# Expert lists in two sections: batches 0 to 6, then batch 7

**Trace summary.** One profiled execution on the slowest core, in us unless ns is written; L12 is line 12 of the kernel. 1 busy time (PEld: TensorE's weight loads), 2 busy tenths in 40 slices (PEclk: granted clock), 3 DMA queues, 4 the chain that ended last, 5 costly groups with the idle time before them and its releaser, 6 DMA issues.

```text
span 1575.3 us, 31231 instructions
## 1 busy us (share of the span) xinstructions
PE 1241.0 (79%) x8928; PEld 697.9 (44%) x8929; DVE 1122.1 (71%) x3220; ACT 858.4 (54%) x1940; POOL 505.0 (32%) x465
## 2 busy tenths in 40 slices
PE   2498897898888649887787778687878798729996
PEld 1244454454454349887222323232323232229996
DVE  5666876867867346886887878688888778445675
ACT  0055554554555417776275757466666666605774
POOL 3200322223122235754322242424241401133554
PEclk9899998999999769999799999898999999959999
DMA  3232112022020213223113021212111110022343
GB/s 117 100 123 78 49 61 88 22 78 92 27 77 16 82 42 81 84 65 112 55 66 91 17 91 30 83 40 61 60 56 52 55 53 15 8 90 67 101 123 99
DMA packets 96272, 106.73 MB, mean 68 GB/s; under 512 B 15192, under 2 KB 82016, under 8 KB 95949
## 3 DMA queue, kind: packets, MB, share of 16 engines
q1 hardware_dynamic: 85112, 82.53, 17.2%
q0 software_dynamic: 8704, 17.06, 3.3%
q10 hardware_dynamic: 2304, 5.28, 1.0%
HBM read 57.27 MB, written 48.07 MB: 67 GB/s over the span
## 4 chain that ended last, share of the span: by engine, by line
PE 50%; DVE 20%; issue 10%; ACT 9%; DMA 5%; SPq 3%; POOL 2%; ACTq 0%; DVEq 0%; POOLq 0%
PE ps L1549 8%; PE ps L1730 8%; PE ps L1533 7%; PE ps L1743 7%; PE ps L1515 7%; DVE negmax L1292 6%; ACT shared L772 4%; PE ps L1575 2%; DMA stacks<-maxparts 2%; PE ps L1636 2%; SPq L520 1%; PE ps L1518 1%; DVE xn L972 1%; ACT oT L780 1%; PE ps L1536 1%
## 5 line engine op out<-in xcount | busy, mean ns | idle before, releaser
L772 ACT ACTIVATE shared<-ps 128x512 f32<-128x512 f32 (+3 forms) x1024 | 500.9, 519 | 432.6 <-PE ps L1533 216.4
L1292 DVE TENSOR_REDUCE negmax<-ps 128x1 f32<-128x512 f32 (+3 forms) x864 | 549.6, 664 | 200.5 <-PE ps L1518 115.4
L1533 PE MATMUL ps<-stacks 128*128 128x512 bf16 (+3 forms) x1024 | 355.8, 359 | 87.7 <-ACT shared L772 58.8
L1515 PE MATMUL ps<-stacks 128*128 128x512 bf16 (+3 forms) x1024 | 343.9, 361 | 86.9 <-DVE negmax L1292 60.3
L1549 PE MATMUL ps<-shared,vones 128*16 128x512 f32 (+3 forms) x2048 | 241.1, 544 | 4.8 <-ACT oT L780 1.3
L1515 PEld LDWEIGHTS ps<-stacks 128*128 128x128 bf16 x1024 | 102.4, 101 | 291.1 <-DVE negmax L1292 199.9
L1533 PEld LDWEIGHTS ps<-stacks 128*128 128x128 bf16 x1024 | 101.2, 99 | 258.1 <-ACT shared L772 192.8
L680 POOL DMA_INDIRECT expert_lists<-rec_out,slots x128 | 124.5, 973 | 243.6 <-DVE rec_out L1258 208.6
L729 POOL DMA_INDIRECT expert_rows<-shared,row_ids x144 | 144.2, 1001 | 159.2 <-DVE shared L1432 134.9
L632 POOL TENSOR_TENSOR rstd<-var_eps,neghalf 128x4 f32<-128x4 f32 x32 | 33.0, 1034 | 291.1 <-DVE var_eps L969 281.5
L1536 PE MATMUL ps<-cbf 128*128 128x128 bf16 x512 | 109.3, 223 | 0.0
(11 more groups left out here) (205 smaller groups left out, 1800.2 us busy)
## 6 DMA issues: line engine op xcount, KB each, us to landing
part_blocks<-parts SPq DMA_DIRECT2D x96, 144.0 KB
stacks<-part_blocks SPq DMA_DIRECT2D x64, 216.0 KB
part_blocks<-parts SPq DMA_DIRECT2D x96, 128.0 KB
stacks<-part_blocks SPq DMA_DIRECT2D x64, 192.0 KB
shared<-expert_lists SPq DMA_DIRECT2D x144, 66.0 KB, 1.9
shared<-in_wstream ACTq DMA_DIRECT2D x16, 322.0 KB, 5.6
ystage<-expert_rows SPq DMA_DIRECT2D x16, 256.0 KB
stacks<-expert_rows SPq DMA_DIRECT2D x16, 256.0 KB
```

The costliest lines, as they stand in the source:

```text
L772: nc.scalar.activation(probs[:, quad % 4, h, 0:w], ps[:, SBANKS + i % EBANKS, 0:w], ACT.Exp, scale=SCALE).then_inc(s["exp_done"], 1)
L1292: nc.vector.tensor_reduce(negmax[:, half, :].rearrange("p (g t q) -> p g t q", g=2, q=NT)[:, g, h0:h0 + nh, q], ps[:, i % SBANKS, 0:nh * w ...
L1515: mm = nc.tensor.matmul(ps[:, i % SBANKS, o:o + w], qstacks[odd][:, first_tile(g) + h, q * P:(q + 1) * P], kstacks[odd][:, first_head(g) + ...
L1533: mm = nc.tensor.matmul(st[:, 0:S - q0], kstacks[odd][:, first_head(g) + h, kt * P:(kt + 1) * P], qstacks[odd][:, first_tile(g) + h, q0:S] ...
```

**Starting point.**

| | before |
|---|---|
| median time | 1574.54 us |
| profiled execution: its own time, its span | 1577.17 us, 1575.3 us |
| granted TensorE clock, mean over the span | 0.924 of full |
| TensorE busy | 1241.0 us (79%) |
| VectorE busy | 1122.1 us (71%) |
| ScalarE busy | 858.4 us (54%) |
| GpSimd busy | 505.0 us (32%) |
| HBM traffic | 67 GB/s over the span |

**Computes.**

```python
x = x + attn_a(layernorm(x))          # 16 heads of 8
x = x + ffn(layernorm(x))
x = x + attn_b(layernorm(x))          # 16 heads of 8
x = x + ffn(layernorm(x))

def ffn(x):                           # 4096 tokens, 8 experts, 128 -> 512 -> 128
    probs = softmax(x @ router_w.T)
    top_w, top_idx = top_k(probs, 2)
    top_w = top_w / (sum(top_w) + 1e-9)
    y = relu(x @ w1[e].T + b1[e]) @ w2[e].T + b2[e]
    return sum over the two chosen experts of top_w * y
```

**Patch.** The records of batches 0 to 6 form a first section of each list, with at most 64 tiles; those of batch 7 a second one, with at most 16, so that a layer has 80 tiles. The table of the first section is made before batch 7's attention ends, and the first tiles start after its last weighted sum. Batch 7's POST, its scatter in two parts and the table of the second section are woven into the tiles at places given by LATE. The first eight weights are loaded by SyncE with the tiles' records, not by ScalarE. To free what POST still uses, the hidden rows, one copied weight and the PSUM banks of the tiles move: the first half of the hidden layer has one bank in place of two. Two small DMAs put back the rows of the stack that the hidden rows overwrite. POST of batch 6 is placed earlier (END_PLACE), and EARLY and LAST have new places. The loops over tiles are unrolled.

```diff
-TILES = TOK * TOPK // P + E
+FIRST_TILES = (B - 1) * S * TOPK // P + E
+MORE_TILES = S * TOPK // P + E
+TILES = FIRST_TILES + MORE_TILES
...
+LATE = {
+    "pool": {"rstd2": 9, "scatter0": 27, "scatter1": 31},
+    "dve": {"oT0": 1, "oT1": 2, "oT2": 3, "oT3": 4, "oproj": 8, "rstd2": 12, "logits": 15, "rexp": 20, "rank": 22,
+            "count": 26, "numbered": 30, "coded": 34},
+    "act": {"onormT": 7, "norm2T": 14, "rec": 14, "rexp": 19},
+    "pe": {"oT0": 1, "oT1": 2, "oT2": 3, "oT3": 4, "onormT": 6, "oproj": 8, "norm2T": 13, "logits": 15, "rank": 20,
+           "number": 29, "code": 33}}
+LAST = {"load": [28, 36, 44, 52, 60, 68, 76], "add": [32, 40, 48, 56, 64, 72, 79], "store": [39, 47, 55, 63, 70, 78]}
...
             def experts(n):                                    # SyncE
-                sp.wait_ge(att["ab"[n]]["scattered"], B * NT * TOPK * 16)
...
+                sp.wait_ge(s["scattered"], (B - 1) * NT * TOPK * 16)
+                sp.wait_ge(s["pv_ready"], 2 * QUADS * B + 4)
+                for tile in range(ROUND):
+                    load(tile, LIST * tile)
+                    sp.dma_start(wbuf[:, tile, :], a["wstream"][tile * P:(tile + 1) * P, :]).then_inc(f["loaded"][tile], 16)
+                for tile in range(ROUND, TILES):
+                    if tile == ROUND:
+                        sp.wait_ge(f["table"], 2 * n + 1)
+                    if tile == FIRST_TILES:
+                        sp.wait_ge(f["table"], 2 * n + 2)
+                        sp.wait_ge(s["scattered"], B * NT * TOPK * 16)
...
             def attention(ph):                                 # TensorE
...
+                number_tiles("ab".index(ph))
                 weighted_sum(ph, B - 1, 2 * QUADS - 1)
-                for name in POST:
-                    side(ph, name, B)
...
+                def up(tile):
+                    pe.wait_ge(f["xT_copied"], done + tile + 1)
+                    if done + tile:
+                        pe.wait_ge(f["h_copied0"], done + tile)
...
+                pe.wait_ge(att[ph]["o_copied"], GROUPS * B + 1)
+                code_tiles(n)
+                rows(0)
+                for tile in range(TILES):
+                    up(tile)
+                    if tile + 1 < TILES:
+                        rows(tile + 1)
+                    if tile:
+                        down(tile - 1)
+                    for name in late_at("pe", tile):
+                        if name == "number":
+                            number_more(n)
+                        elif name == "code":
+                            code_more(n)
+                        else:
+                            side(ph, name, B)
                     for name, c in early_at("pe", tile) if n == 0 else ():
...
```

More of the change, by code:

```diff
@@ L145, in batch_order @@
     names += (PREP[ph] + PREP_END[ph] if following >= 2 else []) + (NORM[ph] if following >= 3 else [])
-    at = [(PLACE[ph][name] - half, name) for name in names if half <= PLACE[ph][name] < half + 1]
+    place = PLACE[ph] if following else END_PLACE
+    at = [(place[name] - half, name) for name in names if half <= place[name] < half + 1]
     return order(ph, eng, True, following >= 1 or not half, at)
@@ L189, in build_program @@
         above, span = const[:, C_ABOVE:C_ABOVE + 2], const[:, C_SPAN:C_SPAN + 2]
-        tile_no = const[:, C_TILE:C_TILE + TILES]
-        cbf = sb("cbf", [P, 6, P], BF16)
-        ident_bf, mask_s, mask_t, before, ones_bf, codes = (cbf[:, i, :] for i in range(6))
+        more, code, expert_no = (const[:, at:at + n] for at, n in ((C_MORE, 1), (C_CODE, 2), (C_EXPERT, 1)))
+        tile_no = const[:, C_TILE:C_TILE + FIRST_TILES]
+        cbf = sb("cbf", [P, 5, P], BF16)
+        ident_bf, mask_s, mask_t, before, ones_bf = (cbf[:, i, :] for i in range(5))
         half = sb("half", [P, NT * 2 * H])
@@ L254, in build_program @@
         lay = sb("lay", [P, B + 1, E])
-        fill = sb("fill", [P, 6])
+        fill = sb("fill", [P, 16])
+        fill_i = sb("fill_i", [P, 2], I32)
         counted = sb("counted", [P, B + 1])
[L257 to L261, removed]
+        taken = sb("taken", [P, 2, B + 1])
+        ahead = sb("ahead", [P, 2, B])
+        filled = sb("filled", [P, 2, 2, B], BF16)
+        filled2 = sb("filled2", [P, 1], BF16)
+        chosen = sb("chosen", [P, 2, FIRST_TILES], BF16)
+        picked = sb("picked", [P, 2, 4, FIRST_TILES], BF16)
+        late_rows = sb("late_rows", [P, FIRST_TILES])
         tile_f = sb("tile_f", [P, TILES])
@@ L290, in build_program @@
         post_bank = ps[:, SBANKS + EBANKS + 1, :]
[L291 removed]
+        outT = xT_bank = ps[:, SBANKS + EBANKS, :]
+        Y_BANK = 3
         def by_tile(bank, w):
@@ L347, in early_at, with late_at @@
             return [name for name, at in EARLY[eng].items() if at == tile]
+        def late_at(eng, tile):
+            return [name for name, at in LATE[eng].items() if at == tile]
         def last_at(what, tile):
@@ L356, in batch_written @@
             for k in range(4):
-                eng.wait_ge(f["scattered"][k], 16 * (n * TILES + min(E * (c + 2), TILES)) // 4)
+                eng.wait_ge(f["scattered"][k], 16 * (n * TILES + (TILES if c == B - 1 else E * (c + 2))) // 4)
         def plain(eng):
@@ L545, in attention @@
                     write_parts(ph, 1, False)
+                    for par in range(2):
+                        r, end = HEADROWS * par + MAXROW + 3, HEADROWS * (par + 1)
+                        sp.dma_start(qstacks[1][r:end, :, :], kstacks[1][r:end, 0:8, :]).then_inc(first["ready"], 16)
+                    sp.wait_ge(first["ready"], 9 * 16)
                     stack(ph, 1, 1, 0, True)
@@ L555, in experts, with load @@
             def experts(n):
-                r0 = n * ROUNDS
-                sp.wait_ge(att["ab"[n]]["scattered"], B * NT * TOPK * 16)
[L559 to L574, removed]
+                s = att["ab"[n]]
+                def load(tile, row):
+                    sp.dma_start(rec_in[:, tile % ROUND, :], list_dram[ds(row, P), :]).then_inc(f["loaded"][tile % ROUND], 16)
+                sp.wait_ge(s["scattered"], (B - 1) * NT * TOPK * 16)
[9 more added lines that the diff above has]
+                        sp.wait_ge(s["scattered"], B * NT * TOPK * 16)
+                    row = sp.value_load(tile_tab[0:1, 1, tile:tile + 1], min_val=0, max_val=NO_LIST)
+                    sp.wait_ge(f["y_copied"], n * TILES + tile - ROUND + 1)
+                    load(tile, row)
                     for name, c in early_at("sp", tile) if n == 0 else ():
@@ L610, in _ @@
             experts(1)
[L611 to L614, removed]
+            load_last(B - 1)
+            for c in range(len(LAST["store"]), B):
+                store(c)
             sp.wait_ge(last["stored"], 16 * B)
@@ L659, in sinh_series @@
                     chain.link(nc.gpsimd.tensor_scalar(ser, ser, k, None, ALU.add))
-                plain(pool)
-                chain.mark(nc.gpsimd.tensor_scalar(em_small[:], u, 1.0, None, ALU.is_lt))
-                chain.end()
+                if part != 0:
+                    plain(pool)
+                    chain.mark(nc.gpsimd.tensor_scalar(em_small[:], u, 1.0, None, ALU.is_lt))
+                    chain.end()
             def log_roots(c):
@@ L677, in scatter_entries @@
                 plain(pool)
-                for t in range(NT):
+                for t in tiles:
                     for k in range(TOPK):
@@ L722, in experts, with scatter @@
             def experts(n):
[L723 to L727, removed]
+                ph = "ab"[n]
+                def scatter(tile):
+                    k = tile % 4
+                    pool.wait_ge(f["id_ready"], n * TILES + tile + 1)
+                    pool.wait_ge(f["y_copied"], n * TILES + tile + 1)
                     plain(pool)
                     nc.gpsimd.indirect_dma_start(
[L730 to L738, removed]
+                        y_dram[:, :], IndirectOffsetOnAxis(row_ids[:, k:k + 1], 0), yrow[:, k, :], None,
+                        bounds_check=TOPK * TOK - 1, oob_is_err=False).then_inc(f["scattered"][k], 16)
+                for tile in range(TILES):
+                    scatter(tile)
+                    for name in late_at("pool", tile):
+                        if name == "rstd2":
+                            rstd_of(ph, 1, B - 1, "norm2_var", "norm2_rstd")
+                        if name == "scatter0":
+                            scatter_entries(ph, B - 1, range(0, 2))
+                        if name == "scatter1":
+                            scatter_entries(ph, B - 1, range(2, NT))
+                    for name, c in early_at("pool", tile) if n == 0 else ():
                         if name == "rows":
@@ L908, in experts @@
-                for k in range(ROUND):
-                    relu(0, k, True)
-                    rows((k + 1) // ROUND, (k + 1) % ROUND)
-                    if k + 2 == ROUND:
-                        act.wait_ge(f["table"], n + 1)
```

(222 more changed lines are left out.)

261 lines of the change are left out of this document (161 added, 100 removed), and 13 rows, old and new, of the table EARLY.

**After the run.** Run time went down by 0.98%.

The changed kernel takes 1562.63 us (median of six runs, 1558.39 to 1564.15), against 1580.13 us for the kernel before (median of six runs, 1572.74 to 1581.19). The ratio over these runs is 0.9902 (95% interval 0.9886 to 0.9919): faster by 1.0%, some 15 us; the two medians differ by 17.5. The forecast was 1548 us, a gain of 26 on the 1574.54 us that were known then.

What follows compares the result with a forecast made beforehand. Both expert stages were taken to end on TensorE, with a gap ahead of the tiles. Per layer 34.5 us less 15.6 and 6 made 13, 26 in both, from 1574.54 to 1548 us; range 1530 to 1565 for 8 in 10.

Steps and rivals of the forecast that it cites:

- The expert stages: Both layers' expert stages, with the gap ahead of them: a net gain of 13 us per layer, 26 in both.
- 34.5 us of gap: Between the last weighted sum and first expert matmul: about 34.5 us go per layer, some 6 us stay.
- eight more tiles: In each layer's expert stage: tiles rise from 72 to 80, costing 8 times 1.95 or 15.6 us.
- the woven matmuls: Batch 7's matmuls among the tiles: 12.00 us at half clock become about 6 us at full clock.
- one premise: Ahead of the tiles: the first eight tiles need only lists scattered before attention ends, and their weights.
- The warning of in-order hand-offs: Some 14 routing hand-offs each holding the tiles: 27 us instead of 6 per layer, near 1590 us; slower: 0.07.
- attention b was counted at nothing: Layer b's preparation among the first layer's tiles: later places may recover or lose some of 6.95 us; counted as nothing.
- 6.95 us wait for the next lists: First layer, at 727.72 us: loads of the next lists held the chain for 6.95 us; no change counted.
- The end: End of the kernel: gains about a microsecond, since only one batch's rows are left to load there.

**Why the prediction was right in sign and too large.**

**The main cause of the gain.** Batch 7's routing (its projection, norm, logits and ranks), its scatter and the table of tiles used to stand in one piece between attention and the experts: from the last weighted sum to the first expert matmul 43.2 us in the first layer (the forecast read 41, from a transpose 2.2 us after that sum) and 40.1 in the second, with TensorE busy 12.00 of 42 us in the first, at a granted clock of 0.50 of full. The change hides this work under the first tiles, and the gaps are 7.0 and 4.2 us. With the routing alone put back ahead of the tiles, and all else as changed, the second layer's gap was 24.3 us and the kernel took 1586.13 us, a ratio of 1.005 to the kernel before instead of 0.9902: weaving the routing is worth some 23 us, more than the whole net gain. The other 16 us of that gap (40.1 less 24.3) went with the scatter, the second table and the order of the loads; no run takes these apart.

**The expert stages: right in sum, partly by luck.** The forecast took about 34.5 us of gap away from each layer, put in 15.6 us for eight more tiles and 6 us for the woven matmuls, and came to 13 us a layer. The traces show 12.6 in the first layer and 13.6 in the second. The gap gave 35.9 us in the second layer (40.1 less 4.2). In the first it gave 36.2, though one premise failed there: the lists of the first tiles were to be scattered before attention ends, and batch 6's landed 2.7 us after it. The tiles with the routing took 22.3 us more in the second layer (166.5 against 144.2), where 15.6 and 6 make 21.6. That match is partly luck. The tiles became cheaper, 1.89 us each instead of 1.95, which the forecast did not foresee; by an estimate from these figures 80 tiles then cost only some 11 us more than 72 did, and the routing, with the idle time it brings, also some 11, near twice the 6 that were forecast for it. The loop over the tiles is unrolled in the diff, and the idle time of 0.13 to 0.19 us at each of its turns is gone; no run was made to show that this is the reason.

**The warning of in-order hand-offs: small here.** The forecast feared that each of some 14 hand-offs of the routing might hold the tiles for a tile's time, 27 us a layer. TensorE stands idle for 4.5 us while the routing runs, and not at all once it is over. Some 2.2 us of this, from 1450 to 1480, come behind GpSimd's scatter: it issues batch 7's records in two bursts of four at about 1.3 us each, ahead of the tiles' own rows, and by the chain of waits tiles wait for their rows to be written (4.19 us at 1451.57). Another 1.8 us, from 1400 to 1420, are a hand-off of the kind feared: the norm's variance is ready at 1403.96, and GpSimd, which has rows of tiles to scatter first, starts on it at 1410.62.

**The step that failed: attention b was counted at nothing.** The forecast named the preparation of attention b among the tiles, said its new places might recover or lose something of a 6.95 us wait for the next lists, and counted nothing. That wait stayed (7.64 us). But the sum had no term at all for what the diff does inside attention b, and that stage became 8.0 us longer (627.9 to 635.9 us from its first maximum to its last weighted sum). Two parts of the diff explain most of it:

- The tiles' hidden rows now lie over rows of attention b's stack (what its score matmuls read), and two copies put these back. They stood in SyncE's queue between the writes of batch 1's parts and its stack, and the queue waited 3.31 us for them, ahead of the load that feeds the fourth batch's norm. With the copies issued early, and the wait where it was, the kernel took 1557.84 us (0.9874 against 0.9902), and the load moved from 44.7 to 41.5 us after the first maximum (41.0 before the change).
- The product that forms the hyperbolic rows was cut in two, with a maximum between the halves. It ends 1.88 us after its start instead of 1.23, once for each of six batches and on the chain of waits. In one piece again it brought the kernel to 1555.78 us (0.9871).

The interval of either run touches the changed kernel's, so each part by itself rests on its trace as well. With both undone the time is clear of it: with the last transposes of batch 1 moved too, which by the trace gained nothing, attention b took 629.7 us and the kernel 1551.51 us, a ratio of 0.9841. That is 25 us under the kernel before, about the 26 that were forecast for the expert stages alone. The 1.8 us by which attention b is still longer than before stay open.

So attention b is the larger part of the miss. With the microsecond at the end the forecast was 27 us; the two traces differ by 17.3, and of the 9.7 that are missing 8.0 are attention b and 1.9 the end. By their ratio the runs gained some 15 us, not 17; these last 2 us lie within the spread of single runs (1558.39 to 1564.15).

The Trainium skill ("DMA: Bandwidth & Descriptors", Rules for kernel authors) advises to issue a DMA early and to wait on its semaphore late, since its fixed cost then overlaps with other work. The traces agree: the same two copies held the queue for 3.31 us where they were issued just ahead of their wait, and do not appear on the chain there when issued some 30 us earlier. What came of it is 3.2 us at the row loads.

**The end: a microsecond the other way.** The forecast gave the end a gain of about a microsecond for having one batch's rows left to load; from the last tile's result to the end it went from 11.9 to 12.8 us. No run was made for it.

**What to carry to other kernels.**

Serial work between two full stages is worth hiding even at the price of padding: here 36 us of a 40 us gap went under the tiles for 22 us more in the tiles. Price every line of the diff, also the ones that only make room: buffers moved for one stage came back as two copies in the next, and an instruction cut in two, in a helper that two stages share, lengthened the stage in which its end was waited for. Where a sum comes out right, check its terms too: here a cheaper tile hid a routing that cost near twice its price. When a shared helper changes, read the chain of waits of each stage that calls it.

**What was not expected.**

A VectorE instruction cut in two cost little in itself (0.68 and 0.68 us against 1.23), but its completion came 0.65 us later, because a maximum of 0.68 us was let in between. Six times in a stage of 630 us, such a delay showed in the time of the whole kernel (0.9871 with the instruction whole, 0.9902 with the halves, the intervals just touching).
